# Picking ten embedding tables in pairs instead of nine one by one, in a DLRM tower

## The edit

Table 26 joins the picked ones. The ten are taken as five pairs, and VectorE makes a one-hot tile for both tables of a pair in one instruction over 1024 numbers, all eight of them; ScalarE makes none. The ids come in once; a "spread" matmul copies a pair's ids to all partitions, and ScalarE copies them out as floats. The tiles of one-hots have 16 buffers. The last two pairs are multiplied in halves of 256 columns; the second halves stand between quarters of the interactions of chunks 0 and 1. Groups of transposes are four for the early 13 gathered features and one for the last four. The last chunk's interaction has two parts: an early one over the first 23 features, whose staged rows are moved at once, and a late one for the last four feature columns. TensorE does small matmuls of the identity, whose results nobody reads, at four places. The three layers of a chunk also stand at other places, as the order at the end of the diff shows.

```diff
+HOTS_FIRST = 2
 TILES = 4
-
-PICKED = (3, 4, 7, 8, 12, 13, 16, 19, 20)
+PAIR = 2
+HALVED = 2
+
+SETS = ((3, 4), (7, 8), (12, 13), (16, 19), (20, 26))
+PICKED = tuple(t for tables in SETS for t in tables)
 
 
 def low_columns(features):
@@ -69,32 +75,42 @@
     H1 = w1.shape[2]
     H2 = w2.shape[2]
     OB1, OB2 = H1 // P, H2 // P
...
+        def late_out(copy, c, h, strips):
+
+            for s in strips:
+                rows_of = products(h, F - LATE)[QUAD * s:QUAD * s + F - 1]
+                last = columns_out(copy, c, h, s, rows_of, slice(TILES - 1, TILES))
+            return last
 
...
+            def spread(p):
+
+                if p >= 1:
+                    pe.wait_ge(s_wanted, p)
+                for t in range(WIDTH[p]):
+                    last = nc.tensor.matmul(wide[:, t, :], chooser[:, FIRST[p] + t:FIRST[p] + t + 1].to_broadcast([K, P]), ids_f[:, :],
+                                            start=True, stop=True)
+                last.then_inc(s_spread, 1)
+
+            def pick(p):
+
+
+                def times(part, t, k, start, stop):
+                    return nc.tensor.matmul(acc[:, pick_bank(p, t), :], part[:, p % 2, t, k, :],
+                                            onehot[:, (HOT[p] + k) % HOTBUFS, t, :], start=start, stop=stop)
+
+                if p >= 2:
+                    pe.wait_ge(s_pickout, p - 1)
+                first = HIGHS_FIRST if p == 0 else 1
+                for t in range(WIDTH[p]):
+                    pe.wait_ge(s_high, FIRST[p] + t + 1)
+                    for k in range(first):
+                        if t == 0:
+                            pe.wait_ge(s_onehot, HOT[p] + k + 1)
+                        times(high, t, k, k == 0, False)
+                for t in range(WIDTH[p]):
+                    pe.wait_ge(s_low, FIRST[p] + t + 1)
+                    for k in range(first):
+                        last = times(low, t, k, False, False)
+                        if t == WIDTH[p] - 1:
+                            last.then_inc(s_used, 1)
+                for k in range(first, PER_ROW[p]):
+                    pe.wait_ge(s_onehot, HOT[p] + k + 1)
+                    for t in range(WIDTH[p]):
+                        times(high, t, k, False, False)
+                        last = times(low, t, k, False, k == PER_ROW[p] - 1)
+                    last.then_inc(s_used, 1)
...
+                if k0 == 0 and half == 1:
+                    pe.wait_ge(s_halfout, half_done(p, 0))
+                for k in range(k0, k1):
+                    if half == 0:
+                        pe.wait_ge(s_onehot, HOT[p] + k + 1)
+                    for t in range(WIDTH[p]):
+                        for part in (high, low):
+                            last = nc.tensor.matmul(acc[:, pick_bank(p, t), cols], part[:, p % 2, t, k, :],
+                                                    onehot[:, (HOT[p] + k) % HOTBUFS, t, cols],
+                                                    start=(k == 0 and part is high),
+                                                    stop=(k == PER_ROW[p] - 1 and part is low))
+                if k1 == PER_ROW[p]:
...
+            def last_transposes():
+
+                pe.wait_ge(s_gath[LASTC][NG - 1], 16 * (F - LATE))
+                for t in range(LATE, F):
+                    bank = (t - LATE) // HALF
+                    if t == LATE + HALF * bank:
+                        pe.wait_ge(s_emb[bank], (END + 1 - bank) // 2)
+                    last = nc.tensor.transpose(tp[:, bank, (t - LATE) % HALF, :], rows[:, LASTC % ROWBUFS, t - K, :],
+                                               ident[:, :])
+                    if t == LATE + HALF * bank + HALF - 1:
+                        last.then_inc(s_tp, 1)
...
+            def late_gram(h, part):
+
+                for e in range(2):
+                    pe.wait_ge(s_embend[e], 1)
+                    pe.wait_ge(s_pairs[e], REGIONS * LASTC + h + 1)
+                for g in range(part * (REGION // 2), (part + 1) * (REGION // 2)):
+                    for s in range(QUADS):
+                        last = nc.tensor.matmul(products(h, F - LATE)[QUAD * s:QUAD * s + F - 1, g, :],
+                                                of_sample(LASTC, s, h * REGION + g, 0, F - 1),
+                                                of_sample(LASTC, s, h * REGION + g, LATE, F), start=True, stop=True)
+                if part == 1:
+                    last.then_inc(s_lategram, 1)
...
+            def keep_busy(c, times):
+
+                o = h1_order(c)[0]
+                bank_free(c, o)
+                for _ in range(times):
+                    nc.tensor.matmul(h1_bank(o), ident[:, :], ident[:, :], start=True, stop=True)
...
+            spread(0)
+            for _ in range(WARM_AGAIN):
+                nc.tensor.matmul(acc[:, 0, 0:P], ident[:, :], ident[:, :], start=True, stop=True)
+            spread(1)
+            done = 0
+            for p in range(WHOLE):
+                if p >= 1:
+                    spread(p + 1)
+                pick(p)
+                for n in range(done, WHILE_PICKING[p]):
+                    transposes(n)
+                done = WHILE_PICKING[p]
+            spread(WHOLE + 1)
+            a, b = WHOLE, WHOLE + 1
+            pick_half(a, 0, 0, MOST)
+            transposes(5)
+            pick_half(b, 0, 0, MOST)
+            transposes(6)
+
+            pick_half(a, 1, 0, 2)
+            transposes(7)
+            pick_half(a, 1, 2, 4)
+            gram(0, 0, 0)
+            pick_half(a, 1, 4, 6)
+            gram(0, 0, 1)
+            pick_half(a, 1, 6, MOST)
+            gram(0, 1, 0)
+            transposes(8)
+            pick_half(b, 1, 0, 2)
+            gram(0, 1, 1)
+            pick_half(b, 1, 2, 4)
+            transposes(9)
+            gram(1, 0, 0)
+            pick_half(b, 1, 4, 6)
+            gram(1, 0, 1)
+            pick_half(b, 1, 6, MOST)
+            gram(1, 1, 0)
+            transposes(10)
+            gram(1, 1, 1)
+            pe.wait_ge(s_w1, 16)
+            pe.wait_ge(s_small, 48)
+            pe.wait_ge(s_dense, 16 * QUADS)
+            layer1(0, h1_order(0))
+            transposes(11)
+            pe.wait_ge(s_w2, 16)
+            layer2(0)
+            transposes(12)
+            layer3(0)
+            layer1(1, h1_order(1))
+            transposes(13)
+            transposes(14)
+            gram(2, 0, 0)
+            layer2(1, (0, 1))
+            gram(2, 0, 1)
+            layer2(1, (2, 3))
+            gram(2, 1, 0)
+            layer3(1)
+            gram(2, 1, 1)
+            transposes(15)
+            keep_busy(2, 8)
+            transposes(16)
+            keep_busy(2, 6)
+            transposes(17)
+            layer1(2, h1_order(2))
+            transposes(18)
+            layer2(2, (0, 1))
+            gram(3, 0, 0)
+            gram(3, 0, 1)
+            layer2(2, (2, 3))
+            gram(3, 1, 0)
+            gram(3, 1, 1)
+            last_transposes()
+            layer3(2)
+            late_gram(0, 0)
+            late_gram(0, 1)
+            late_gram(1, 0)
+            late_gram(1, 1)
+            keep_busy(3, 6)
+            pe.wait_ge(s_moved[LASTC % 2], moved_count(LASTC))
...
+            def one_hot(p, k):
+                n = HOT[p] + k
+                if n >= HOTBUFS:
+                    dve.wait_ge(s_used, n - HOTBUFS + 1)
+                nc.vector.tensor_scalar(onehot[:, n % HOTBUFS, 0:WIDTH[p], :], wanted[:, p % 2, 0:WIDTH[p], :],
+                                        rownum[:, k:k + 1],
+                                        None, ALU.is_equal).then_inc(s_onehot, 1)
+
+            def split_low(i):
+                p, t = SET_OF[i], i - FIRST[SET_OF[i]]
+                k = PER_ROW[p]
+                dve.wait_ge(s_high, i + 1)
+                if p >= 2:
+                    dve.wait_ge(s_used, HOT[p - 1])
+                nc.vector.tensor_tensor(low[:, p % 2, t, 0:k, :], table[:, i % TABLEBUFS, 0:k, :],
+                                        high[:, p % 2, t, 0:k, :].bitcast(F32), ALU.subtract).then_inc(s_low, 1)
+
...
+            def early_part(h):
+                dve.wait_ge(s_gram, LASTC * REGIONS + h + 1)
+                if h == 0:
+                    dve.wait_ge(s_moved[LASTC % 2], moved_count(LASTC - 2))
+                for s in (0, 1):
+                    last = stage_out(nc.vector.tensor_copy, LASTC, h, s, LATE - 1)
+                if h == REGIONS - 1:
+                    last.then_inc(s_stage[0], 1)
+                early_out(nc.vector.tensor_copy, h, (0, 1)).then_inc(s_pairs[0], 1)
+
...
```

More of the change, by code:

```diff
@@ L71, in dlrm_tower @@
     OB1, OB2 = H1 // P, H2 // P
-    PR = picked[0].shape[0] // PICK_ROWS
+    PR = 125
+    NSETS = len(SETS)
+    WHOLE = NSETS - HALVED
+    WIDTH = [len(tables) for tables in SETS]
+    FIRST = [sum(WIDTH[:p]) for p in range(NSETS)]
+    PER_ROW = [picked[FIRST[p]].shape[0] // PR for p in range(NSETS)]
+    HOT = [sum(PER_ROW[:p]) for p in range(NSETS + 1)]
```

(168 more changed lines are left out.)

482 lines of the change are left out of this document (200 added, 282 removed).

## The computation

```python
# 27 tables of 128 columns: ten have 1000 rows, the others 1250, 12500 or 125000; 512 samples
e = jnp.stack([tbl_0[ids[:, 0]], ..., tbl_26[ids[:, 26]]], axis=1)   # 512 x 27 x 128
inter = jnp.einsum('bnd,bmd->bnm', e, e)
i, j = jnp.triu_indices(27, k=1)
z = inter[:, i, j]                                                   # 351 products
h = jnp.concatenate([z, dense_ctx], axis=1)                          # 512 x 367
h = jnp.maximum(h @ W_top1 + b_top1, 0.0)                            # 512 wide
h = jnp.maximum(h @ W_top2 + b_top2, 0.0)                            # 256 wide
y = h @ W_top3
```

## Baseline

| what | before |
|---|---|
| median of 3 runs | 124.22 us (123.99 to 125.86) |
| the profiled execution: its time, its span | 125.28 us, 123.4 us |
| TensorE (PE) busy, matmuls | 95.1 us (77%) |
| VectorE (DVE) busy | 65.8 us (53%) |
| ScalarE (ACT) busy | 62.1 us (50%) |
| GpSimd (POOL) busy | 77.1 us (62%) |
| chain that ended last, share of GpSimd | 60% |
| mean granted TensorE clock | 0.931 |
| first and last picking matmul start | 11.6 us, 61.0 us |

### One profiled run, no edit

The page is one execution under the profiler, slowest core; times in us unless marked ns, Lnnn a source line. Parts: engine busy times, 40 slices in busy tenths (PEclk is TensorE's granted clock), DMA queues, the critical chain, the costliest instruction groups (busy, mean ns, idle before and its releaser), DMA issues.

```text
span 123.4 us, 3514 instructions
## 1 busy us (share of the span) xinstructions
PE 95.1 (77%) x1472; PEld 78.1 (63%) x1472; DVE 65.8 (53%) x178; ACT 62.1 (50%) x145; POOL 77.1 (62%) x80
## 2 busy tenths in 40 slices
PE   4922999594879989296988097999679948678793
PEld 4922768382758657073876076999579928677691
DVE  0065448755798884769059707942496140583212
ACT  0009172919799691949138807832484302572121
POOL 3877888878888888877878787877777750000000
PEclk9996579999999999999999965799999995899999
DMA  1899884858576799842112122221212210000000
GB/s 46 175 266 214 204 243 138 227 161 216 147 230 183 189 233 255 213 153 90 56 48 68 44 72 56 61 59 52 61 51 65 54 64 0 5 8 4 6 0 0
DMA packets 6147, 13.63 MB, mean 110 GB/s; under 512 B 2198, under 2 KB 2458, under 8 KB 6004
## 3 DMA queue, kind: packets, MB, share of 16 engines
q1 hardware_dynamic: 3828, 8.69, 26.1%
q0 software_dynamic: 2304, 4.72, 15.1%
HBM read 13.28 MB, written 0.00 MB: 108 GB/s over the span
## 4 chain that ended last, share of the span: by engine, by line
POOL 60%; issue 19%; PE 8%; DMA 5%; DVE 2%; SPq 2%; POOLq 1%
POOL rows L314 60%; PE hid L370 3%; PE gram L363 2%; DMA rows<-in_tbl_dram,idx 2%; SPq L290 2%; DMA pairs<-stage 2%; DMA idx<-in_ids_dram 1%; DVE pairs L193 1%; PE hid L388 1%; PE acc L370 1%; POOLq L95 1%; DVE stage L195 1%; PE tp L396 1%; PE tp L352 0%; DVE h L482 0%
## 5 line engine op out<-in xcount | busy, mean ns | idle before, releaser
L314 POOL DMA_INDIRECT rows<-in_tbl_dram,idx x72 | 76.2, 1058 | 22.7 <-issue 21.6
L334 PE MATMUL acc<-onehot,high 125*128 125x512 f32 x72 | 29.2, 434 | 12.9 <-issue 5.1
L497 DVE TENSOR_SCALAR onehot<-wanted,rownum 125x512 fp32r<-125x512 int32 x63 | 26.0, 482 | 8.2 <-DMA wanted<-in_ids_picked_dram 8.2
L334 PEld LDWEIGHTS acc<-onehot,high 125*128 125x128 f32 x72 | 13.8, 201 | 20.4 <-ACT onehot L577 6.8
L341 PE MATMUL acc<-onehot,low 125*128 125x512 f32 x72 | 26.3, 412 | 0.0
L193 DVE COPY pairs<-gram 27x64 f32<-27x64 f32 x64 | 13.8, 216 | 14.4 <-PE gram L363 13.5
L363 PE MATMUL gram<-embT 128*27 128x26 f32 x1024 | 15.0, 202 | 7.4 <-issue 3.8
L363 PEld LDWEIGHTS gram<-embT 128*27 128x27 f32 x1024 | 12.7, 115 | 10.1 <-issue 8.7
L193 ACT COPY pairs<-gram 27x64 f32<-27x64 f32 x64 | 13.1, 205 | 11.3 <-PE gram L363 10.3
L501 DVE TENSOR_TENSOR low<-table,high 125x1024 fp32r<-125x1024 f32 x9 | 11.1, 1229 | 13.3 <-ACT high L564 13.3
L564 ACT CAST high<-table 125x1024 fp32r<-125x1024 f32 x9 | 9.4, 1048 | 14.7 <-issue 11.5
(11 more groups left out here) (35 smaller groups left out, 61.1 us busy)
## 6 DMA issues: line engine op xcount, KB each, us to landing
table<-in_tbl_dram SPq DMA_DIRECT2D x9, 448.0 KB
wanted<-in_ids_picked_dram SPq DMA_DIRECT2D x9, 250.0 KB
rows<-in_tbl_dram,idx POOLq DMA_INDIRECT x72, 4.8
w_sb<-in_w_dram SPq DMA_DIRECT2D x1, 1024.0 KB, 14.1
w_sb<-in_w_dram SPq DMA_DIRECT2D x1, 512.0 KB, 8.7
table<-in_tbl_dram SPq DMA_DIRECT2D x9, 52.0 KB
pairs<-in_dense_dram SPq DMA_DIRECT2D x4, 8.0 KB
pairs<-stage SPq DMA_DIRECT2D x4, 4.5 KB
```

The lines of the kernel that those rows point to most:

```text
L314: pool.indirect_dma_start(rows[:, c % ROWBUFS, t, :], None, gathered[t], bass.IndirectOffsetOnAxis(ap=idx[:, c, t:t + 1].bitcast(U32), axi ...
L334: nc.tensor.matmul(acc[i % 2][:, :], high[:, i % 2, k, :], onehot[:, i % 2, k, :], start=(n == 0), stop=False)
L497: nc.vector.tensor_scalar(onehot[:, i % 2, k, :], wanted[:, i % TABLEBUFS, :], rownum[:, k:k + 1], None, ALU.is_equal).then_inc(s_onehot, 1)
```

## Measured

The edit cost 3.3% of the run time.

The changed kernel takes 128.78 us (median of 4 runs, 127.71 to 129.42), the kernel before, in the same comparison, 124.89 us. The ratio is 1.033, with a 95% interval of 1.020 to 1.045: slower by 3.9 us. The ratio leaves out one run of the kernel before (125.86 us) that was slower as a whole than its others.

A forecast was written before the change was run, and what follows sets the result against it. The prediction took GpSimd's chain of 72 gathers to bound the kernel. Its terms were 124.2 - 5.0 (fewer gathers) + 3 (longer waits) - 5 (shorter tail) = 117.2 us; it predicted 117.0 us, range 113.5 to 121.0.

The forecast's parts named there:

- GpSimd bounds the kernel, so four gathers less are 5.0 us less: GpSimd's chain of gathers: one gather fewer for each of four chunks, 4 x 1.25 = 5.0 us off the chain.
- The longer comparisons give 3 us back on the gathers: Gathers during picking: VectorE's longer comparisons (0.7 us each) raise their waiting from 8.0 to 11 us, +3 us.
- The growth with the squares of the durations: Gathers' waiting on VectorE: grows with squared operation durations, about 24 to 34, so 8.0 us become 11.
- From the last landing to the end it will be 16 us: Tail behind the last gather's landing: 3.6, 2.6, 1.3, 3.9 and 4.7 us sum to 16 us instead of 21.2.
- The first term: Start of the tail: from the last gather's landing to the end of the evictions, 3.6 us.
- a 5 us gain: Tail behind the last gather's landing: 16 us instead of 21.2 us, so -5 us.
- TensorE's additional work (about 6 us) fits under the gathers: TensorE during picking: sixteen more picking matmuls and ten spreads, about 6 us, should fit under the gathers.

## Review

### Why the prediction was wrong

**Main cause.** The end does not hang on GpSimd's gathers but on TensorE's fixed order of work: in the profile of the changed kernel no instruction waits for a gather at all, and 69% of the chain that ended last is TensorE. The change adds work to that order, has TensorE stand still for two moves of staged rows (2.15 and 2.61 us), and makes the last chunk's part longer. The ledger by the two profiles: up to the end of chunk 1's interaction the changed kernel is 9.7 us ahead (67.3 us against 77.0), one more table included. From there to the start of chunk 3's interaction it takes 34.9 us against 27.5 and gives 7.4 us back. From that start to the end it takes 24.5 us against 18.9, another 5.6. That is the 3.3 us by which the span grew (126.7 against 123.4 us). Moving chunk 2's interaction ahead of chunk 1's layers, and nothing else, brought the kernel back to 124.8 us, the time of the kernel before.

By the terms of the prediction the last gather would have started at 99.7 - 5.0 + 3 = 97.7 us, landed at 100.2 and left 16.1 us: a span of 116.3. Measured were 93.6, about 96.1 and 30.6 us. The steps of the prediction one by one:

- **"GpSimd bounds the kernel, so four gathers less are 5.0 us less": wrong, and the first step that failed.** The last gather did start 6.1 us earlier (93.6 against 99.7 us). But in the kernel before, TensorE had been idle for only 1.93 us when the last gather landed, so its own queue was just behind. With the tenth table alone added to the kernel before, the last gather started at 94.0 us, nothing waited for a gather any more, and the kernel took 128.7 us instead of 124.8: the picking ended 3.3 us later, and chunk 3's interaction started 1.7 us later. A chain that ends last with 60% on one engine says which engine ended last, not how far the next one is behind. Gathers are not without weight, though: with four more of them ahead of all others the changed kernel took 134.9 us, because transposes early in TensorE's order then waited 1.5 us for rows and a longer move and a stretch at the lower clock added to it.
- **"The longer comparisons give 3 us back on the gathers": wrong, without weight.** The comparisons took 0.746 us, near the estimate of 0.7, but the waiting of the gathers was 7.0 us, not 11. The growth with the squares of the durations did not show.
- **"From the last landing to the end it will be 16 us": wrong by 15 us, the step that cost most.** By the 2.5 us from start to landing in the kernel before, the last gather landed at about 96.1 us, 30.6 us before the end. To the end of the last eviction the prediction had 3.6 us and it was 13.5; for the late interaction 2.6, it was 5.0; for the identity matmuls 1.3, it was 2.9; for layer 1 3.9, it was 4.6; behind it 4.7, it was 4.5. The first term is an error of order: it let the early part start when its features are there. Layer 1 of chunk 2 stands before it, with three groups of transposes and identity matmuls between it and chunk 2's interaction, and had to wait until 95.5 us for the move of chunk 2's staged rows; the early part started at 102.2 us, and its copies held up the last eviction until 109.6. With chunk 2's interaction put ahead of chunk 1's layers, the early part started at 97.4 us.
- **The rest of the tail.** The late interaction multiplies by four columns only and took as long (5.0 us) as the whole one of the kernel before (4.7 us): it has as many matmuls, a gap of 1.49 us, and the lower clock (granted 0.50 from 110 to 119 us, after TensorE had been busy for 1.09 us of 3 while the early products were copied). Starting chunk 3 earlier did not help enough: with chunk 2's layers behind the early part the kernel took 125.9 us, and with both reorderings 126.8 us. In both, three gaps like that one took 5.3 and 5.6 us, where the end of the changed kernel has two of 2.3 us together. Undoing the two parts gave 127.7 us, which is within the scatter of the 128.8; together with chunk 2's interaction first it gave 126.3 us, 1.5 us more than with the two parts, since then the move is waited for. So the two-part form is worth 1.5 us at best, while the prediction counted on it for nearly all of a 5 us gain.
- **"TensorE's additional work (about 6 us) fits under the gathers": it failed with its premise.** TensorE was busy for all of 10 to 40 us and still 9.7 us ahead at the end of chunk 1's interaction, so the picking did not grow as a whole. But there was nothing to fit under: no instruction waits for a gather, and that stretch of TensorE is on the chain that ended last.
- **Not the cause: the identity matmuls.** Without the three runs of them between interactions and layers the kernel took 129.9 us, 1.1 us more, which is within the scatter.

What stays open: how the 3.9 us divide. Single edits gave back 4.0 us (order), 1.1 (one part, within the scatter) and 2.8 (chunk 2's layers later), but they don't add up, since each moves the stretches of lower clock and the gaps. No run has the changed kernel with nine tables, so the price of the tenth was measured only in the kernel before.

### What to carry to other kernels

Before taking work from the engine that ends last, look how long the next engine in line had been waiting for it: here it was 1.9 us, so not much more than that was to be had at the end from 5.0 us of gathers. Splitting the last stage so that a part runs early pays only if the in-order queue reaches that part early; follow the queue back through every wait that stands ahead of it. And price a second, narrower pass by its count of instructions, not by its columns.

### What the runs showed of the hardware

**Gaps at a fixed count of TensorE instructions.** Behind the picking, TensorE stands still in 30 places of the ten profiled kernels for 0.8 to 2.4 us where the profile names no releaser, 26 of them inside the interactions, whose matmuls are many and short. Two, of 0.83 us each, stand between transposes and the interaction that needs their copies; the changed kernel has a wait of the same 0.83 us there, and its profile names VectorE's copy. The other 28 are these. Counting TensorE's instructions in the order of the trace (matmuls, as many weight loads, and 46 to 62 semaphore and drain instructions) gives where each gap falls: in the kernel before behind 1217, 1985 and 2752 of them, in the changed kernel behind 3008 and 3521, with chunk 2's layers behind the early part behind 2753, 3009 and 3521. Each of the 28 is 192 or 193 instructions past a multiple of 256. The page of the changed kernel counts the packets of the instruction queue (packets, MB, share):

```profile
q8 instruction: 14, 0.23, 0.7%
```
